# Local attention layers: probabilities scaled on GpSimd, a second buffer for the projection's weights, a new order of the work, and row norms moved into full attention

## The chip, the cores and the metric

The kernel runs on one core of a Trainium2 chip. The metric is the device time of one execution in microseconds. Its engines are TensorE (PE; PEld is its weight load), VectorE (DVE), ScalarE (ACT), GpSimd (POOL) and SyncE (SP), which issues nearly all DMAs.

## The reference, cut to what matters

Two residual blocks are computed on x of 16 x 256 x 128 in float32: a selective scan and an expert layer first, then full attention and six local layers. The change touches the second block, which is

```python
x = x + _L1_attn_ref(_layernorm(x), ...)        # full attention, 16 heads of 8
x = x + _L1_ffn_ref(_layernorm(x), ...)         # six local layers, without an outer norm of their own
def _L1_ffn_ref(x, ...):
    for i in range(6):
        x = attn_layer(shift_tokens(x), Wqkv[i], q_scale[i], k_scale[i], Wo[i]) + x
        x = ffn_layer(shift_tokens(x), ln_g[i], ln_b[i], W1[i], b1[i], W2[i], b2[i]) + x
    return x
```

`attn_layer` projects to queries, keys and values of 16 heads of 64, normalises q and k per head, rotates them, and lets each window of 32 rows look at itself and the window before it, by a softmax. `ffn_layer` is a layer norm, a projection to twice 341, a GELU gate and a projection back. `shift_tokens` delays half of the channels by one row.

## The kernel before, in words

All rows stay in SBUF as X, 128 partitions x 32 tiles x 128 (16 sequences of two tiles). The stages run one after the other, with a barrier between them: `selective_scan`, `expert_layer`, `full_attention`, `normalise_all`, `local_layers`, `add_and_store`.

**full_attention** (from L914) works item by item, an item being a sequence b. Its turns have 16 heads h; VectorE takes the row maxima of the scores of one head (`highest`, L1067) out of two PSUM banks ps_s in turn, and in two turns behind the last head of an item its rows are added into X (`add_out`, L1097 and L1100, at h = 10 of turn b + 2). SP copies the split queries and keys (`stack`). GpSimd splits them (`parts`).

**normalise_all** (from L2306) then takes the statistics of all 32 tiles (L115), the power -1/2 for all on GpSimd (L140), stores X to HBM in one DMA of 2 MB (L2317), waits for it, and writes the normalised rows over X (L2326). The stored rows are added again at the very end.

**local_layers** (from L1392) has 96 items n, layer n // 16 and sequence n % 16. Each engine has a list of steps for one turn, written out by hand in a function `turn(a, b, c, d)`: a is the newest item, b, c and d are the items one, two and three turns older. All 96 turns follow each other with nothing between layers. The steps of an item are:

- SP loads the shifted rows: xs for attention (`attention_rows`), xf for the feed-forward part (`ff_rows`, which waits for attention's add, x_attn); both end in L1577. `values_down` (L1594, L1595) copies the values one window down to Vs when all four value copies of the item are made.
- TensorE: `turn_x`, twelve `project(j)` (L1687: j = 6t + c for tile t; c = 0, 1 are queries, 2, 3 keys, 4, 5 values) in two banks ps_w, eight `turn_qk(t, c)` (L1697), two `scores(G)` (L1711, L1720) into the two banks ps_s, four `turn_probs(g)` (L1732, transposes of E), four `weigh(g)` (L1749), `out_proj` (L1764), `turn_normed` (L1775), three `gated(k)` (L1788), `ff_out` (L1801, L1804).
- ScalarE: `squares` (L1873), `values` (L1883), `keep_qk` (L1893, L1895), `expo(g)` (L1902), `keep_probs(g)` (two copies, L1913 and L1914), `outputs(g)` (L1923), `ff_input`, `gelu(k)`, `logs` and `roots`. Its table of functions is loaded four times a turn, twice by `tables_for_exp` (L1968).
- VectorE: `sum_squares` (L2030), `rotate` (L2043, L2045), and for each group g of probabilities `maxima` (L2053), `lower` (L2060), `sums` (L2069), `invert` (L2076) and `normalise` (L2083: E = ps_s x den); then `add_attention` (L2092), `ff_stats` (L2100 to L2106), `ff_norm` (L2114), `multiply(k)` (L2126), `add_ff` (L2134).
- GpSimd: `add` (L2228), `clamp`, `refine` (L2242 to L2248), `scale` (L2257), `ff_rstd` (L2265).

The lowering, the exponential and the sums work in place on ps_s, and `scores` of the next half waits until `normalise` has read the banks (norm_done). Wqkv has one buffer of 1536 columns x 2 halves. `load_qkv(l, k)` loads half k of layer l (768 KB, L1547) and waits until the last item of the layer before has projected all that this half serves; `next_qkv` calls it in the SP queue ahead of `attention_rows` and `ff_rows` of the same turn. The other weights (Wo, W1, W2) have two buffers; `load_later` fetches them after the fifth item of the layer before.

```python
def turn(l, k):
    i = l * SEQS + k
    values_down(i - 2, (k - 2) % 2)
    next_qkv(l, k - 2, 1)
    next_qkv(l, k - 1, 0)
    attention_rows(i, (k) % SEQS)
    ff_rows(i - 3, (k - 3) % SEQS)
```

## Time and profile before

| what | us |
|---|---|
| median of 3 runs | 4617.66 (4611.27 to 4621.48) |
| the profiled execution | 4610.12 |
| its span, first to last instruction | 4607.5 |
| full attention's last add into X begins at | 1220.21 |
| first load of the local layers is issued at | 1255.53 |
| last feed-forward add (L2134) begins at | 4590.7 |
| first load of `add_and_store` is issued at | 4592.45 |
| mean granted clock of TensorE | 0.962 of full speed |

Times in the trace are counted from the span's first instruction. A busy time is the time in which an engine has at least one instruction under way; a mean is that of one instruction, and successive instructions overlap a little, so that they follow each other more closely than their means. A gap in brackets is idle time of the engine just before the row, with what ended it; "issue" stands for a gap that nothing visible ends.

### The profile page before, as it was taken

What the parts mean: (1) busy time and instruction counts of PE and PEld (TensorE: products, weight loads), DVE (VectorE), ACT (ScalarE), POOL (GpSimd) and SP (SyncE); (2) the same over time, 40 slices, a digit from 0 to 9 for tenths busy, and PEclk for the clock granted to TensorE, in tenths of its full rate; (3) what the DMA queues carried; (4) which work ended last, traced back from release to release, by engine and by line L of the source; (5) the groups of instructions that cost most, each with busy time, mean ns of one, the idle gap of its engine ahead of it and who ended that gap; (6) DMA issues with size and microseconds to landing.
All of it is one profiled execution on the core that took longest, in us unless ns stands there. A gap on an engine that the chain in (4) does not pass through costs nothing. (4 is left out here: it accounts for less than half of the span.)

```text
span 4607.5 us, 147709 instructions
## 1 busy us (share of the span) xinstructions
PE 4151.5 (90%) x58824; PEld 3055.8 (66%) x58824; DVE 3684.9 (80%) x7093; ACT 3309.1 (72%) x6161; POOL 2551.7 (55%) x3050
## 2 busy tenths in 40 slices
PE   6888849499589999999999999999999999899996
PEld 4666636377447776777767777677767777677775
DVE  4999945466478888888878888788878888788884
ACT  5777713266367877888878888788878888788885
POOL 1777710311066665666656666566656666566662
PEclk8999969799799999999999999999999999999998
DMA  1000000233121111111112111121111211111111
GB/s 28 15 15 15 11 10 0 51 59 60 49 47 44 42 34 49 49 34 42 34 47 51 34 42 35 46 52 34 42 47 34 51 34 41 48 34 41 35 37 55
DMA packets 188686, 176.08 MB, mean 38 GB/s; under 512 B 130927, under 2 KB 171128, under 8 KB 177144
## 3 DMA queue, kind: packets, MB, share of 16 engines
q1 hardware_dynamic: 184952, 166.45, 15.1%
q8 instruction: 465, 7.62, 0.7%
q14 instruction: 197, 1.61, 0.1%
q10 hardware_dynamic: 3072, 0.40, 0.1%
HBM read 23.82 MB, written 4.20 MB: 6 GB/s over the span
## 5 line engine op out<-in xcount | busy, mean ns | idle before, releaser
L2228 POOL TENSOR_TENSOR l_qk<-l_qk,l_t 128x512 f32<-128x512 f32 x768 | 972.6, 1272 | 565.9 <-DVE l_t L2045 565.6
L1687 PE MATMUL l_ps_w<-l_Wqkv,l_sT 128*128 128x512 f32 x2304 | 1159.2, 612 | 25.9 <-DMA l_Wqkv<-in_w_qkv_dram 12.0
L2257 POOL TENSOR_TENSOR l_qk<-l_qk,l_rn 128x512 f32<-128x512 f32 x768 | 798.1, 1050 | 21.5
L1873 ACT ACTIVATE l_sq<-l_ps_w 128x512 f32<-128x512 f32 x768 | 460.3, 599 | 226.3 <-PE l_ps_w L1687 220.8
L1687 PEld LDWEIGHTS l_ps_w<-l_Wqkv,l_sT 128*128 128x128 f32 x2304 | 395.5, 192 | 255.9 <-issue 190.0
L2030 DVE TENSOR_REDUCE l_n<-l_sq 128x8 f32<-128x512 f32 x768 | 509.5, 674 | 67.4 <-ACT l_sq L1873 51.3
L1697 PE MATMUL l_ps_t<-ident,l_qk 128*128 128x128 f32 x3072 | 472.3, 276 | 10.3 <-POOL l_qk L2257 4.1
L1697 PEld LDWEIGHTS l_ps_t<-ident,l_qk 128*128 128x128 f32 x3072 | 355.4, 141 | 99.4 <-issue 76.0
L1749 PE MATMUL l_ps_o<-l_PTz,l_Vs 128*64 128x64 f32 x6144 | 404.9, 230 | 8.9 <-issue 7.5
L1749 PEld LDWEIGHTS l_ps_o<-l_PTz,l_Vs 128*64 128x64 f32 x6144 | 314.9, 138 | 124.6 <-ACT l_PTz L1914 78.4
L1749 PE MATMUL l_ps_o<-l_PTz,l_V 128*64 128x64 f32 x6144 | 386.9, 223 | 10.9 <-issue 10.7
L1764 PEld LDWEIGHTS l_ps_o<-l_Wo,l_oT 128*128 128x128 f32 x3072 | 358.0, 192 | 45.6 <-issue 45.6
L642 POOL TENSOR_TENSOR m_dBu<-m_Bs,m_du 128x512 f32<-128x512 f32 x256 | 324.9, 1276 | 99.7 <-ACT m_Bs L535 97.1
L1764 PE MATMUL l_ps_o<-l_Wo,l_oT 128*128 128x128 f32 x3072 | 358.7, 275 | 0.1
L1895 ACT COPY l_kT<-l_ps_t 128x512 f32<-128x512 f32 x384 | 224.1, 584 | 173.3 <-PE l_ps_t L1697 165.4
L1893 ACT COPY l_qT<-l_ps_t 128x512 f32<-128x512 f32 x384 | 224.7, 585 | 150.7 <-PE l_ps_t L1697 138.2
L1749 PEld LDWEIGHTS l_ps_o<-l_PTz,l_V 128*64 128x64 f32 x6144 | 317.5, 139 | 11.9 <-issue 11.9
L2069 DVE TENSOR_REDUCE l_den<-l_ps_s 128x8 f32<-128x512 f32 x384 | 263.6, 687 | 71.3 <-ACT l_ps_s L1902 64.3
L2043 DVE TENSOR_TENSOR l_qk<-l_ps_w,l_ownq 128x512 f32<-128x512 f32 x384 | 263.5, 686 | 70.3 <-ACT l_sq L1873 68.0
L1720 PE MATMUL l_ps_s<-l_kT,l_qT 64*32 64x64 f32 x24576 | 289.7, 225 | 31.9 <-issue 31.7
L577 DVE TENSOR_TENSOR_SCAN m_hs<-m_ps_dA,m_dBu 128x512 f32<-128x512 f32 x256 | 310.4, 1213 | 5.8 <-ACT m_ps_dA L543 5.7
L1720 PEld LDWEIGHTS l_ps_s<-l_kT,l_qT 64*32 64x32 f32 x24576 | 281.5, 105 | 47.7 <-issue 37.4
(284 smaller groups left out, 9508.3 us busy)
## 6 DMA issues: line engine op xcount, KB each, us to landing
l_Vs<-l_V SPq DMA_DIRECT2D x96, 768.0 KB, 5.4
l_Vs<-l_V SPq DMA_DIRECT2D x96, 128.0 KB, 5.3
l_Wqkv<-in_w_qkv_dram SPq DMA_DIRECT2D x12, 768.0 KB, 4.7
m_stack<-m_T SPq DMA_DIRECT2D x192, 32.0 KB, 1.9
a_qs<-a_qs SPq DMA_DIRECT2D x96, 64.0 KB
a_ks<-a_ks SPq DMA_DIRECT2D x32, 192.0 KB
l_xs<-X SPq DMA_DIRECT2D x96, 64.0 KB
l_xf<-X SPq DMA_DIRECT2D x96, 64.0 KB
```

Source lines behind the costliest of these rows:

```text
L577: nc.vector.tensor_tensor_scan(hs[k % 4][:, :, :].rearrange("p j l -> p (j l)"), ps_dA[k % 2][:, :], dBu[k % RING][:, :, :].rearrange("p j ...
L642: nc.gpsimd.tensor_tensor(dBu[k % RING][:, :, :], Bs[k % RING][:, :, :], du[g][:, :].unsqueeze(1).to_broadcast([P, NS, SEQ]), ALU.mult).th ...
L1687: nc.tensor.matmul(ps_w[j % 2][:, :], sT[:, t * P:t * P + P], Wqkv[:, c * CH:c * CH + CH], start=True, stop=True).then_inc(qkv_made, 1)
L1697: ins = nc.tensor.transpose(ps_t[:, x * P:x * P + P], qk[:, 4 * t + c, x * P:x * P + P], ident[:, :])
L1720: ins = nc.tensor.matmul(ps_s[hf][WIN * c:WIN * c + WIN, c0:c0 + 2 * WIN], qT[s][r:r + D, 4 * G + j, w * WIN:w * WIN + WIN], kT[s][r:r + D ...
L1749: ins = nc.tensor.matmul(ps_o[D * y:D * y + D, c0:c0 + P].rearrange("p (e o q) -> p e o q", e=2, o=2)[:, :, odd, :], (V if odd else Vs)[s] ...
L1764: ins = nc.tensor.matmul(ps_o[:, t * P:t * P + P], oT[:, j, t * P:t * P + P], Wo[:, half_l, j, :].rearrange("p a n -> p (a n)"), start=(j ...
L1873: nc.scalar.activation(sq[c % 2][:, :], ps_w[j % 2][:, :], ACT.Square).then_inc(sq_done, 1)
L2030: nc.vector.tensor_reduce(n2[:, t, HC * c:HC * c + HC], sq[c % 2][:, :].rearrange("p (h e) -> p h e", h=HC), AX_X, ALU.add).then_inc(n2_ma ...
L2069: nc.vector.tensor_reduce(den[g % 2][:, :], ps_s[g % 2][:, :].rearrange("p (h k) -> p h k", h=8), AX_X, ALU.add).then_inc(summed, 1)
L2228: nc.gpsimd.tensor_tensor(qk[:, 4 * t + c, :], qk[:, 4 * t + c, :], t2[c % 2][:, :], ALU.add).then_inc(roped, 1)
L2257: nc.gpsimd.tensor_tensor(v, v, rn[:, t, HC * c:HC * c + HC].unsqueeze(2).to_broadcast([P, HC, D]), ALU.mult).then_inc(scaled, 1)
```

## The change

Three things are done.

1. `normalise_all` is gone. `full_attention` gets the DRAM tensor `store` and takes, for each item, moments, variance, power, store and normalised rows inside its own turns: `moments` and `spread` of item b - 4 at h = 5 and 7, `norm_rows` of item b - 6 at h = 13, and what is left of the last four items behind the loop.
2. In the local layers, the lowering writes to E in SBUF, the exponential and the sums work on E, and `normalise` becomes a multiplication of E in place on GpSimd. `scores` waits for `lowered` instead of `norm_done`. The lowering takes over the wait until the transposes of E two groups before are made.
3. Wqkv gets two buffers. A whole layer (1.5 MB) is loaded in one DMA, after the fifth item of the layer before, ahead of `load_later`. `values_down` moves behind the two row loads in SP's turn. All four engines have a new order of steps.

```diff
 # full_attention
+    def keep(b):                                   # SP
+        sp.wait_ge(x_ready, b + 1)
+        need(sp, stored, 16 * b)
+        at = slice(b * TPS, b * TPS + TPS)
+        sp.dma_start(store[:, at, :], X[:, at, :]).then_inc(stored, 16)
-    for b in range(SEQS):
-        stack(b)
+    for b in range(SEQS + 4):
+        if b < SEQS:
+            stack(b)
+        if b >= 4:
+            keep(b - 4)
+    def inverse(b):                                # GpSimd, after parts(b + 7)
+        pool.wait_ge(var_ready, b + 1)
+        at = slice(b * TPS, b * TPS + TPS)
+        nc.gpsimd.tensor_tensor(scale[:, at], var[:, at], root[:, :], ALU.pow).then_inc(scale_ready, 1)
+    def moments(b):                                # VectorE
+        dve.wait_ge(x_ready, b + 1)
+        for t in range(TPS):
+            nc.vector.bn_stats(stats[:, b * TPS + t, :], X[:, b * TPS + t, :]).then_inc(bn_done, 1)
+    def spread(b):
+        dve.wait_ge(bn_done, TPS * (b + 1))
+        for t in range(b * TPS, b * TPS + TPS):
+            nc.vector.bn_aggr(mv[:, t, :], stats[:, t, :]).then_inc(aggr_done, 1)
+        dve.wait_ge(aggr_done, TPS * (b + 1))
+        nc.vector.tensor_scalar(var[...], mv[...], EPS, None, ALU.add).then_inc(var_ready, 1)
+    def norm_rows(b):
+        dve.wait_ge(scale_ready, b + 1)
+        dve.wait_ge(stored, 16 * (b + 1))
+        for t in range(TPS):
...
+            ins = nc.vector.tensor_scalar(X[:, at, :], X[:, at, :], mv[:, at, 0:1], scale[:, at:at + 1],
+                                          ALU.subtract, ALU.mult)
+        ins.then_inc(x_normed, 1)
...
+    for b in range(SEQS - 4, SEQS):
+        if b >= SEQS - 2:
+            moments(b)
+            spread(b)
+        norm_rows(b)
 # local_layers
-    Wqkv = sb("Wqkv", [P, 3 * INNER])
+    Wqkv = sb("Wqkv", [P, 2, 3 * INNER])
+    def load_qkv(l):
+        need(sp, qkv_made, 12 * SEQS * (l - 1))
+        sp.dma_start(Wqkv[:, bass.ds(l % 2, 1), :].rearrange("p a n -> p (a n)"),
+                     w_qkv[bass.ds(l, 1), :, :].rearrange("a c n -> c (a n)")).then_inc(wqkv_in, 16)
     def turn(l, k):
         i = l * SEQS + k
-        values_down(i - 2, (k - 2) % 2)
-        next_qkv(l, k - 2, 1)
-        next_qkv(l, k - 1, 0)
         attention_rows(i, (k) % SEQS)
         ff_rows(i - 3, (k - 3) % SEQS)
+        values_down(i - 1, (k - 1) % 2)
...
             if k == 4:
+                load_qkv(l + 1)
                 load_later(l + 1)
...
     def scores(G):
-        need(pe, norm_done, GROUPS * n + 2 * G)
+        need(pe, lowered, GROUPS * n + 2 * G)
...
     def lower(g):
+        need(dve, pt_turned, GROUPS * n + g - 1)
-        nc.vector.tensor_tensor(ps_s[g % 2] ..., ps_s[g % 2] ..., nmax ..., ALU.add).then_inc(lowered, 1)
+        nc.vector.tensor_tensor(E[g % 2] ..., ps_s[g % 2] ..., nmax ..., ALU.add).then_inc(lowered, 1)
...
+    def normalise(g):                              # GpSimd; VectorE's is gone
+        pool.wait_ge(inverted, GROUPS * n + g + 1)
+        probs = E[g % 2][:, :].rearrange("p (h k) -> p h k", h=8)
+        nc.gpsimd.tensor_tensor(probs, probs, den[g % 2][:, :].unsqueeze(2).to_broadcast([P, 8, 2 * WIN]),
+                                ALU.mult).then_inc(norm_done, 1)
```

The new orders, one turn each, steps of one item joined:

```python
# TensorE
b.turn_qk(0,3); c.weigh(0); b.turn_qk(1,0); b.project(11); d.turn_normed; a.turn_x; c.weigh(1); a.project(0)
b.turn_qk(1,1); a.project(1); d.gated(0); b.turn_qk(1,2); c.turn_probs(2); a.project(2); b.scores(0); c.weigh(2)
a.project(3); c.turn_probs(3); a.project(4); d.gated(1); c.weigh(3); a.project(5); b.turn_qk(1,3); a.project(6)
a.project(7); c.out_proj; a.turn_qk(0,0); a.project(8); a.project(9); b.turn_probs(0); d.gated(2); a.turn_qk(0,1)
b.scores(1); d.ff_out; a.turn_qk(0,2); b.turn_probs(1); a.project(10)
# ScalarE
b.keep_qk(0,2); c.keep_probs(1); b.keep_qk(0,3); c.outputs(0); b.keep_qk(1,0); b.values(1,4); a.channels
b.values(1,5); c.expo(2); d.ff_input; a.squares(0,0); b.keep_qk(1,1); a.squares(0,1); c.expo(3); c.outputs(1)
b.keep_qk(1,2); c.keep_probs(2); a.squares(0,2); d.gelu(0); c.outputs(2); a.squares(0,3); c.keep_probs(3)
tables_for_exp; b.expo(0); a.values(0,4); a.values(0,5); a.logs(0); c.outputs(3); a.roots(0); a.squares(1,0)
b.keep_qk(1,3); b.expo(1); a.squares(1,1); d.gelu(1); a.keep_qk(0,0); a.squares(1,2); a.squares(1,3)
b.keep_probs(0); d.gelu(2); tables_for_exp; a.logs(1); a.keep_qk(0,1); a.roots(1)
# VectorE
a.rotate(0,0); a.sum_squares(0,0); c.sums(3); a.sum_squares(0,1); a.rotate(0,1); c.invert(3); a.sum_squares(0,2)
a.rotate(0,2); b.maxima(0); d.multiply(0); b.lower(0); a.rotate(0,3); a.sum_squares(0,3); b.sums(0); b.invert(0)
b.maxima(1); b.lower(1); a.rotate(1,0); a.rotate(1,1); b.sums(1); a.sum_squares(1,0); a.sum_squares(1,1)
d.multiply(1); c.add_attention; a.sum_squares(1,2); a.sum_squares(1,3); a.rotate(1,2); d.multiply(2); b.invert(1)
c.ff_stats; a.rotate(1,3); d.add_ff; c.ff_norm; b.maxima(2); b.maxima(3); b.lower(2); b.lower(3); b.sums(2); b.invert(2)
# GpSimd
b.add(1,3); c.normalise(2); b.scale(1,3); a.add(0,0); c.normalise(3); a.add(0,1); a.add(0,2); a.clamp(0)
a.add(0,3); b.normalise(0); a.refine(0); a.scale(0,0); a.scale(0,1); a.add(1,0); a.scale(0,2); a.scale(0,3)
a.clamp(1); a.add(1,1); b.normalise(1); a.refine(1); a.scale(1,0); c.ff_rstd; a.scale(1,1); a.add(1,2); a.scale(1,2)
```

## Rows read from the trace of the kernel before

**Rows 1.** The page's first part: busy us, share of the span, instructions.
```profile
PE 4151.5 (90%) x58824; PEld 3055.8 (66%) x58824; DVE 3684.9 (80%) x7093; ACT 3309.1 (72%) x6161; POOL 2551.7 (55%) x3050
```

**Rows 2.** Tile X, feed-forward add: count, ns min/median/max, first and last start.
```profile
L2134 DVE TENSOR_TENSOR X<-X,l_ps_f x96: 408/410/422, 1391.9 to 4590.7; 128x256 f32<-128x256 f32 x96
```

**Rows 3.** Busy time by stretch; us, PE, PEld, DVE, ACT, POOL, clock; sum: boundaries.
```profile
2787.50:2852.90 65.40, 64.90 (x1069) 47.98 (x1068) 57.83 (x113) 54.51 (x99) 42.90 (x55) 1.00 0.16 39
...
1391.90:4520.20 3128.30, 3016.90 (x49154) 2227.41 (x49149) 2667.48 (x5153) 2513.44 (x4509) 1975.58 (x2485) 0.99 0.16 41
...
sum 386.80, PE 339.45 PEld 249.75 DVE 289.55 ACT 273.11 POOL 214.60; mean PE 67.89 PEld 49.95 DVE 57.91 ACT 54.62 POOL 42.92
```

**Rows 4.** TensorE's waits, 1392 to 4520: total us, times, longest.
```profile
PE l_ps_f L1775 <- DVE l_xn L2114: 41.3, 63, 6.7
PE l_ps_s L1720 <- issue: 27.6, 27, 3.4
PE l_ps_o L1749 <- issue: 18.2, 18, 1.9
```

**Rows 5.** Timelines of VectorE and SP at the handover: start, us, instruction.
```profile
1220.21 0.42 DVE L1100 TENSOR_TENSOR X<-X,a_bo 128x256 f32<-128x256 f32 x1
...
1255.53 0.70 SPq L1575 DMA_DIRECT2D l_xs<-X  x1
```

**Rows 6.** VectorE's groups (busy, mean ns), a stretch and a wait of attention.
```profile
L2326 DVE TENSOR_SCALAR X<-X,n_mean,n_rstd x32 | 8.6, 342 | 14.4 <-DMA store<-X 13.5 <-issue 0.9
...
L115 DVE BATCH_NORM_STATS2 stats_n<-X x32 | 7.6, 294 | 2.2 <-PEq L42 1.5 <-issue 0.7
...
1040.00:1145.00 105.00, 102.84 (x1256) 82.19 (x1255) 70.35 (x156) 63.94 (x140) 17.66 (x20) 1.00 0.38 60
...
PEld a_ps_s L1280 <- DVE a_nmax L1067: 10.7, 26, 0.4
```

**Rows 7.** The page's DMA issues: count, KB each, us to landing.
```profile
l_Wqkv<-in_w_qkv_dram SPq DMA_DIRECT2D x12, 768.0 KB, 4.7
```

**Rows 8.** Timelines of VectorE, SP and TensorE at the last layer boundary.
```profile
3968.74 0.41 DVE L2092 TENSOR_TENSOR X<-X,l_ps_o 128x256 f32<-128x256 f32 x1
...
3975.39 0.66 SPq L1575 DMA_DIRECT2D l_xf<-X  x1
...
3985.71 0.69 PE L1775 MATMUL l_ps_f<-ident,l_xn 128*128 128x128 f32 x2 [6.34 <-DVE l_xn L2114]
```

**Rows 9.** Groups of VectorE and GpSimd in the local layers: busy us, mean ns.
```profile
L2083 DVE TENSOR_TENSOR l_E<-l_ps_s,l_den 128x512 f32<-128x512 f32 x384 | 263.1, 685 | 7.1 <-DVE l_den L2076 0.5
...
L2257 POOL TENSOR_TENSOR l_qk<-l_qk,l_rn 128x512 f32<-128x512 f32 x768 | 798.1, 1050 | 21.5
...
L2114 DVE TENSOR_SCALAR l_xn<-l_xf,l_mv,l_rstd 128x128 f32<-128x128 f32 x192 | 91.2, 514 | 0.5 <-POOL l_rstd L2265 0.5
```

**Rows 10.** Timelines of TensorE, ScalarE and VectorE in a clean turn.
```profile
2831.60 0.58 ACT L1914 COPY l_PTz<-l_ps_p 64x512 f32<-64x512 f32 x1
...
2833.74 1.28 ACT L1968 ACT_TABLE_LOAD   x1
...
2836.69 1.03 PE L1788 MATMUL l_ps_f<-l_xnT,l_W 128*85 128x256 f32 x4
2837.56 1.88 PE L1687 MATMUL l_ps_w<-l_Wqkv,l_sT 128*128 128x512 f32 x4
...
2842.84 0.60 PE L1697 MATMUL l_ps_t<-ident,l_qk 128*128 128x128 f32 x4
2843.28 1.88 PE L1687 MATMUL l_ps_w<-l_Wqkv,l_sT 128*128 128x512 f32 x4
...
2844.01 0.41 DVE L2092 TENSOR_TENSOR X<-X,l_ps_o 128x256 f32<-128x256 f32 x1
...
2851.32 0.49 DVE L2100 BATCH_NORM_STATS2 l_stats<-l_xf 128x6 f32<-128x128 f32 x2 [2.27 <-DMA l_xf<-X]
...
2854.84 0.44 PE L1775 MATMUL l_ps_f<-ident,l_xn 128*128 128x128 f32 x2 [0.25 <-DVE l_xn L2114]
```

More of the change, by code:

```diff
@@ L911, in expert_layer, with full_attention @@
         sem.clear()
-def full_attention(nc, X, ident, w_q, b_q, w_k, b_k, w_v, b_v, w_o, b_o, table):
+def full_attention(nc, X, ident, w_q, b_q, w_k, b_k, w_v, b_v, w_o, b_o, table, store):
     H, D = 16, 8
@@ L1149, in _ @@
                                 add_out(b - 2)
-                dve.wait_ge(x_ready, SEQS)
+                        if b >= 4 and h == 5:
+                            moments(b - 4)
+                        if b >= 4 and h == 7:
+                            spread(b - 4)
+                        if b >= 6 and h == 13:
+                            norm_rows(b - 6)
+                for b in range(SEQS - 4, SEQS):
[3 more added lines that the diff above has]
+                    norm_rows(b)
+                dve.wait_ge(x_normed, SEQS)
             @block.scalar
@@ L1676, in project @@
                             pe.wait_ge(sT_ready, n + 1)
[L1677 to L1679 removed]
+                            pe.wait_ge(wqkv_in, 16 * (layer + 1))
                         if j < 2:
@@ L1815, in turn @@
                 def turn(a, b, c, d):
-                    b.project(10)
-                    b.turn_qk(1, 1)
+                    b.turn_qk(0, 3)
+                    c.weigh(0)
+                    b.turn_qk(1, 0)
                     b.project(11)
@@ L1822, in turn @@
                     a.project(0)
+                    b.turn_qk(1, 1)
                     a.project(1)
+                    d.gated(0)
+                    b.turn_qk(1, 2)
                     c.turn_probs(2)
-                    b.turn_qk(1, 2)
-                    d.gated(0)
                     a.project(2)
+                    b.scores(0)
                     c.weigh(2)
@@ L1830, in turn @@
                     c.turn_probs(3)
+                    a.project(4)
                     d.gated(1)
+                    c.weigh(3)
+                    a.project(5)
                     b.turn_qk(1, 3)
-                    b.scores(0)
-                    c.weigh(3)
-                    a.project(4)
-                    a.project(5)
-                    d.gated(2)
                     a.project(6)
@@ L1844, in turn @@
                     b.turn_probs(0)
+                    d.gated(2)
                     a.turn_qk(0, 1)
                     b.scores(1)
+                    d.ff_out()
+                    a.turn_qk(0, 2)
                     b.turn_probs(1)
-                    a.turn_qk(0, 2)
-                    d.ff_out()
-                    a.turn_qk(0, 3)
-                    b.weigh(0)
-                    a.turn_qk(1, 0)
+                    a.project(10)
                 items(pe, steps, turn)
@@ L2183, in turn @@
                     a.rotate(1, 2)
+                    d.multiply(2)
+                    b.invert(1)
+                    c.ff_stats()
                     a.rotate(1, 3)
-                    c.ff_stats()
+                    d.add_ff()
+                    c.ff_norm()
                     b.maxima(2)
-                    d.add_ff()
+                    b.maxima(3)
                     b.lower(2)
+                    b.lower(3)
+                    b.sums(2)
+                    b.invert(2)
                 nc.vector.memset(xs[0:1, 0, D:], 0.0).then_inc(edges, 1)
@@ L2292, in turn @@
                     a.clamp(1)
+                    a.add(1, 1)
+                    b.normalise(1)
+                    a.refine(1)
+                    a.scale(1, 0)
+                    c.ff_rstd()
+                    a.scale(1, 1)
+                    a.add(1, 2)
+                    a.scale(1, 2)
                 nc.gpsimd.memset(half[:, :], -0.5).then_inc(zeroed, 1)
@@ L2303, in local_layers @@
         sem.clear()
-def normalise_all(nc, X, store):
-    with ExitStack() as ctx:
-        mean = ctx.enter_context(nc.sbuf_tensor("n_mean", [P, TILES], F32))
-        rstd = ctx.enter_context(nc.sbuf_tensor("n_rstd", [P, TILES], F32))
-        stored = ctx.enter_context(nc.semaphore("n_stored"))
-        normed = ctx.enter_context(nc.semaphore("n_normed"))
-        layernorm_stats(nc, X, mean, rstd, "n")
-        with nc.Block() as block:
-            @block.sync
-            def _(sp):
-                sp.dma_start(store, X[:, :, :]).then_inc(stored, 16)
-            @block.vector
-            def _(dve):
-                dve.wait_ge(stored, 16)
-                with dve.Fori(0, TILES // 8) as r:
-                    for k in range(8):
-                        t = bass.ds(8 * r + k, 1)
-                        row = X[:, t, :].rearrange("p a c -> p (a c)")
-                        nc.vector.tensor_scalar(row, row, mean[:, t], rstd[:, t],
-                                                ALU.subtract, ALU.mult).then_inc(normed, 1)
-                dve.wait_ge(normed, TILES)
 def add_and_store(nc, X, store, out):
```

157 lines of the change are left out of this document (67 added, 90 removed).

## The prediction

> **What bounds the kernel now.** I read the page first: TensorE is busy for 90% of the span, VectorE for 80%, ScalarE for 72%, GpSimd for 55% [rows 1]. The local layers are most of it. Each item ends with one add into X at L2134; there are 96, from 1391.9 to 4590.7 us, so a turn takes (4590.7 - 1391.9) / 95 = 33.7 us [rows 2]. The table by stretches shows what a turn is made of: in two clean turns (65.40 us) TensorE is busy for 64.90, VectorE for 57.83, GpSimd for 42.90 [rows 3]. TensorE is the bound, so only its idle time, its waits and its clock can be won. Over the 92 turns from 1391.9 to 4520.2 it is busy for 3016.9 of 3128.3 us, and its three longest groups of waits are 41.3 us for VectorE's normed rows (L2114), and 27.6 and 18.2 us that no event ends ("issue") [rows 4]. Scores and weighing, where these two fall, are streams of small matmuls, and the change keeps all of them.
>
> **Handover.** Full attention's last add starts at 1220.21, the first load of the local layers (L1575) is issued at 1255.53: 35.3 us in which TensorE has nothing [rows 5]. In the new kernel moments, variance, store and normalising of items 0 to 11 lie inside attention. Behind the last add remain: the rows of items 12 and 13 (4 x 0.34), moments, two aggregates and a variance for items 14 and 15 (estimated at 2 x 1.1 with their waits: 0.29 for a moment, no more for each of the others), two powers on GpSimd with the way there and back (estimated at 1.0 each, the price of a GpSimd operation on 512 columns), the last rows (4 x 0.34) and the start of the next block (1.0, likewise) [rows 5, 6]. That is 1.4 + 2.2 + 2.0 + 1.4 + 1.0 = 8.0 us. The last store is 128 KB; the old one of 2 MB let VectorE wait for 13.5 us, the power on GpSimd included [rows 6]; a sixteenth lands beside the 8.0, or adds up to 4. Plus the last add itself and a barrier, 0.8: 35.3 - 8.8 = **-26.5** (bounds -20 and -29).
>
> **What attention pays.** 2 x 0.29 + 3 x 0.2 (estimated from the moments) + 2 x 0.34 = 1.9 us more of VectorE a turn, 12 times inside the loop. TensorE is busy for 102.84 of 105 us there, VectorE for 70.35, so a third of it is free; TensorE's loads wait for its maxima for only 10.7 us in 300 [rows 6]. But the score banks are two, and a piece of 0.5 to 0.7 us ahead of a maximum can reach TensorE. Bounds 0 and 12 x 1.9 = 23; near the low end, the row of the waits being the nearest: **+4**. SP's stores wait for an add of two turns ago, so nothing queues behind them but one issue a turn.
>
> **Start of the local layers.** The weights of layer 0 are one load of 1.5 MB ahead of the constants, no longer half of it. A load of half that size takes 4.7 us to land [rows 7], a fixed part included, so the second half in front adds up to 4.7 to the first projection and to VectorE's tables: **+4** (0 to 6).
>
> **Layer boundaries.** Here is most of the gain. SP loads half of the next weights only when the last item has projected, and xs and xf of that turn stand behind this wait in SP's queue. At the last boundary attention's add starts at 3968.74, but its xf is issued at 3975.39 instead of half a microsecond later; TensorE then stands still for 6.34 us before it can transpose the normed rows [rows 8]. After that comes the wait for the weights themselves. The ten turns at the five boundaries, two each, take 386.8 us [rows 3]. The other 82 take 3128.3 - 386.8 = 2741.5, or 33.43 each. So the boundaries cost 386.8 - 334.3 = 52.5 us. With a second buffer the load is issued after the fifth item, a layer ahead, and its condition was met 16 turns before. What can stay is some disturbance by 1.5 MB and the later weights in one go: eight issues on SP behind a shift of values, with xs next and xf only at the other end of the turn. **-50** (bounds -53 and -20).
>
> **The turn itself.** VectorE loses four multiplications of 0.69 us, GpSimd gets four like its own of 1.05 (L2257) [rows 9], 4.2 us a turn. In two clean turns it has 22.5 us free, so 11.2 in one [rows 3]: it goes from 21.5 to 25.7 of 32.7. The price is 1.5 times VectorE's in these rows. The Trainium skill (GPSIMD Engine Reference, Engine selection) speaks against the move: elementwise work with two inputs belongs on VectorE, as GpSimd is about 2 times slower (4497 against 2293 ns at 2048 columns). By that ratio the four would take 5.4 us instead of 4.2, and the sum would be the same, with 1.2 us less room on GpSimd.
>
> What TensorE gains is the small stop before the transpose of the normed rows: 41.3 us less the four long ones of about 6.4 leaves 15.7, some 59 times 0.27 [rows 4, 8]. I follow that chain in a clean turn, and the durations of this paragraph and the next are from it [rows 10]. The first work behind the output projection starts at 2842.84. VectorE adds at 2844.01, xf lands and its statistics start at 2851.32 (7.3 us), the transpose starts at 2854.84, 0.25 late. So the chain is 12.0 us and TensorE has 11.75 of work beside it. The new order puts gated(2) behind the projection (+0.87, from 2836.69 to 2837.56) and moves one transpose of four (0.44) past it: 12.2 us of work. On VectorE, between statistics and rows, stood a maxima, an add and a lowering; now a rotation, which is two operations of that shape, and the add: equal. Before attention's add stand sums(1), two sums of squares and multiply(1), which waits for ScalarE's gelu(1) behind squares(1,1) and a table load (0.6, 1.28 and half a microsecond of gelu, 2.4 us, square and gelu taken as the copy of 0.58) while the projection of 32 matmuls runs; VectorE's next item in the old turn was no earlier. The stop goes: **-16** (bounds -25 and +10).
>
> Elsewhere I laid the four new orders side by side; the closest place is weigh(3). From the end of project(3) TensorE has a transpose of four, a projection and a gated product (0.44 + 0.86 + 0.87 = 2.2 us); ScalarE has a square, begun some 0.2 later, of which 0.5 passes before its successor starts, and two copies of 0.58, 1.9 us: 0.3 to spare. project(6) has 0.4, behind the same copies, a table load (1.28), an exponential and a copy.
>
> Scores now wait for lowered, not for the multiplication: that only frees them. Exponential and sums read E in SBUF instead of PSUM; the work stays 128x512: nothing. The last three turns keep their chain: nothing.
>
> **Sum.** -26.5 + 4 + 4 - 50 - 16 = -84.5. The profiled execution took 4610.1 (span 4607.5 and 2.6 around it): 4525.6. The median of the runs, 4617.66, stands 7.5 above it; of that I take a third and forecast **4528**.
>
> **Rivals.**
> 1. The small stop stays, or another of its size comes (weigh(3), project(6)). For it: margins of some tenths, and l_xn takes 0.51 us here against 0.34 for the same operation on 128x128 where GpSimd rests [rows 6, 9], so a fuller GpSimd may stretch it more. Time 4528 + 16 = 4544; 20%. The Trainium skill (SBUF — State Buffer, Who interferes with whom) has VectorE's tensor_scalar share a port pair with GpSimd, the later one blocking for the whole instruction; the stretched row agrees. By that rule alone this rival would be the likelier one.
> 2. Slower than before: GpSimd, in order, becomes late. normalise(2) is second in its queue and waits for invert(2), and every add and scale of the item stands behind; if the transpose of probabilities finds it one such operation (1.05 us) late beyond its margin, each turn pays it: 92 x 1.05 = 97, so 4528 + 16 + 97 = 4641. It decides against the kernel from (68.5 + 9) / 92 = 0.84 us a turn. Against it: 11.2 us free. 5%.
> 3. The issue stops (46 us in the two rows) shift with the new order, since scores(0) now comes 4 us earlier and falls on other transfers: two thirds of them (30 us) less or more, 4498 or 4558; 8% and 7%.
> 4. Attention pays nearly in full: +17, 4545; 7%.
> 5. The larger load only moves the boundary stop: xf late once a layer as now, 5 x 10, 4578; 6%. It would mean that the buffer does not do what it says.
> 6. Something that I did not see leaves it within 0.2% (9 us, about what a measurement of this kernel can tell from none): 2%.
> The forecast itself has 45%.
>
> **Range.** 4485 to 4572: it holds the forecast, rivals 1, 3 and 4 and their sums with the bounds; it leaves out 2, 5 and 6 and a tail. Faster by over 0.2%: 92%; within it: 3%; slower: 5%.
>
> **What would show it.** First l_xs issued 8 to 9 us after attention's last add instead of 35; all pairs of turns near 65 to 67 us, none at 75 or more; the wait of L1775 for l_xn down from 41.3 to below 10, and none for l_Wqkv behind layer 0; GpSimd's normalise at 1.05 us, 384 times; issue stops at scores and weighing near 46 us. I am wrong if TensorE waits for l_E (rival 2), if l_ps_o or l_ps_w wait for ScalarE in each turn (rival 1), or if attention grows by more than a few us.

## The result, and the profile after

The changed kernel takes 4590.2 us (median; 4581.3 to 4600.5) beside 4619.6 us (4611.3 to 4627.1) of the kernel before on the same chip: a ratio of 0.9938, 95% interval 0.991 to 0.9965. On another chip the ratio was 0.9962 (0.9949 to 0.9976). It is faster by 0.4 to 0.6%, where 2% was forecast: 4528 us, range 4485 to 4572. The profiled execution is the slowest of its four, 4600.5 us, with a span of 4598.6 against 4607.5 before. So these two traces differ by 8.9 us, and that is what the rows below have to explain.

The page's busy line and the 96 adds that end the items:

```profile
PE 4145.4 (90%) x58824; PEld 3039.6 (66%) x58824; DVE 3522.8 (77%) x6750; ACT 3334.3 (73%) x6161; POOL 2948.6 (64%) x3449
...
L2172 DVE TENSOR_TENSOR X<-X,l_ps_f x96: 410/411/421, 1371.6 to 4582.3; 128x256 f32<-128x256 f32 x96
```

The load moved as the diff says: VectorE from 3684.9 to 3522.8 us, GpSimd from 2551.7 to 2948.6 [rows 1]. The first item now ends 20.3 us earlier, the last only 8.4: the 95 turns between them take 3210.7 us, 11.9 more than before [rows 2].

**The handover did what was forecast.** VectorE's and SP's timelines (start us, us, instruction):

```profile
1225.79 0.42 DVE L1123 TENSOR_TENSOR X<-X,a_bo 128x256 f32<-128x256 f32 x1
...
1233.95 0.71 SPq L1623 DMA_DIRECT2D l_xs<-X  x1
```

From attention's last add to the first load of the local layers 8.2 us pass, where it was 35.3 [rows 5]. Attention's last add itself is 5.6 us later than before; 2.0 of these had passed before attention began (its first statistics start at 809.3 us, not 807.3).

**The boundaries did, too.** Busy time by stretch (us; PE, PEld, DVE, ACT, POOL; clock, DMA share, GB/s): first a pair of undisturbed turns, then the 92 turns, then the sum over the five pairs of turns at the boundaries:

```profile
3185.30:3251.50 66.20, 64.67 (x1070) 47.69 (x1068) 54.41 (x105) 54.93 (x99) 51.03 (x63) 1.00 0.16 38
...
1371.60:4512.20 3140.60, 3005.71 (x49130) 2208.41 (x49129) 2511.48 (x4785) 2537.20 (x4509) 2350.92 (x2853) 1.00 0.16 41
...
sum 338.60, PE 325.27 PEld 238.91 DVE 272.83 ACT 275.18 POOL 255.24; mean PE 65.05 PEld 47.78 DVE 54.57 ACT 55.04 POOL 51.05
```

The five pairs fell from 386.8 to 338.6 us [rows 3], 48.2 less. The loss is in all other turns: the 82 of them take 3140.6 - 338.6 = 2802.0 us, 34.17 each, against 33.43 before; 0.74 more, times 82, is 60.5. And 60.5 - 48.2 = 12.3 is the difference of the two windows of 92 turns (3140.6 and 3128.3). Even an undisturbed turn is longer, 33.1 us against 32.7. What TensorE waits for there (us in total, times, longest):

```profile
PE l_ps_f L1821 <- DVE l_xn L2152: 67.5, 91, 0.8
PE l_ps_o L1795 <- issue: 32.1, 24, 4.4
PE l_ps_s L1766 <- issue: 28.7, 26, 3.4
PE l_ps_w L1732 <- issue: 3.9, 1, 3.9
```

Before, the wait for `l_xn`, the normed rows of the feed-forward part, was 41.3 us in 63 times, of which four long ones at boundaries made 25.6 and the rest 15.7 [rows 4]. The long ones are gone, as forecast. The small one, which was to vanish, is there in 91 of 92 turns and is three times as long, 0.74 us. That is 51.8 us more than 15.7, most of the 60.5. The stops in issue are no cause of that size: the three rows here sum to 64.7 us and smaller ones bring them to 66.7; before, they were 59.2, the 45.8 of [rows 4], 2.1 and 1.4 at two more lines and

```profile
PE l_ps_p L1732 <- issue: 6.4, 5, 1.4
PE l_ps_t L1697 <- issue: 3.5, 3, 1.5
```

**Why the rows are late.** The timelines of VectorE, GpSimd and TensorE in one turn, around the transpose of the rows:

```profile
3184.66 0.68 DVE L2091 TENSOR_TENSOR l_t<-l_ps_w,l_crossk 128x512 f32<-128x512 f32 x1
3185.26 0.41 DVE L2172 TENSOR_TENSOR X<-X,l_ps_f 128x256 f32<-128x256 f32 x1
3185.59 1.65 DVE L2152 TENSOR_SCALAR l_xn<-l_xf,l_mv,l_rstd 128x128 f32<-128x128 f32 x2
3187.16 1.27 DVE L2099 TENSOR_REDUCE l_nmax<-l_ps_s 128x8 f32<-128x512 f32 x2
...
3184.20 0.72 POOL L2306 TENSOR_TENSOR l_rstd<-l_var,l_half 128x2 f32<-128x2 f32 x1 [0.58 <-DVE l_var L2144]
3184.89 1.04 POOL L2290 TENSOR_TENSOR l_qk<-l_qk,l_rn 128x512 f32<-128x512 f32 x1
3185.89 1.26 POOL L2261 TENSOR_TENSOR l_qk<-l_qk,l_t 128x512 f32<-128x512 f32 x1
...
3187.30 0.44 PE L1821 MATMUL l_ps_f<-ident,l_xn 128*128 128x128 f32 x2 [0.77 <-DVE l_xn L2152]
```

Two operations on 128x128 take 1.65 us. Read the ends: the first takes 0.42 us and ends at 3186.01, just behind the end of GpSimd's scaling at 3185.93; the second takes 1.30 us and ends at 3187.24, just behind the end of GpSimd's next addition at 3187.15, which began at 3185.89 without a gap. The same look at a turn of the kernel before:

```profile
2853.84 0.95 DVE L2114 TENSOR_SCALAR l_xn<-l_xf,l_mv,l_rstd 128x128 f32<-128x128 f32 x2
...
2853.17 1.28 POOL L2228 TENSOR_TENSOR l_qk<-l_qk,l_t 128x512 f32<-128x512 f32 x1
2854.59 1.10 POOL L2257 TENSOR_TENSOR l_qk<-l_qk,l_rn 128x512 f32<-128x512 f32 x1
```

There the first row operation (0.69 us, to 2854.53) also ended just behind a GpSimd operation (2853.17 + 1.28 is 2854.45), but GpSimd's next one, which scales what this one had added, began only at 2854.59, and the second row operation slipped in with 0.34 us. The new order has an independent pair there, scaling and addition, and no gap.

These two turns are no exceptions. Before, 91 of the 96 pairs of row operations read 0.7 and 0.3 us; in the changed kernel 91 of 96 read 0.4 and 1.3. And of the changed kernel's 192 row operations 186 last over 0.38 us: each of them ends 81 to 86 ns behind the end of a GpSimd operation (before, 95 of 192, at 82 to 87 ns). The group as a whole:

```profile
L2152 DVE TENSOR_SCALAR l_xn<-l_xf,l_mv,l_rstd 128x128 f32<-128x128 f32 x192 | 156.1, 852 | 1.0 <-POOL l_rstd L2306 1.0
```

The theory (P) is a lock: an operation of this form does not run while one of GpSimd's does.

**Stops in issue.** TensorE and SP in one of four turns of 38 to 40 us:

```profile
3019.16 1.66 PE L1766 MATMUL l_ps_s<-l_kT,l_qT 64*32 64x64 f32 x128
3025.19 0.34 PE L1795 MATMUL l_ps_o<-l_PTz,l_Vs 128*64 128x64 f32 x4 [4.37 <-issue]
...
3015.51 1.61 SPq L1601 DMA_DIRECT2D l_Wqkv<-in_w_qkv_dram  x1
3017.52 3.45 SPq L1612 DMA_DIRECT2D l_Wo<-in_l_wo_dram  x4
```

Stops of 3.3 to 4.4 us without a releaser stand 5 to 10 us behind four of the five loads of 1.5 MB inside the layers, and TensorE's granted clock is half for 3.4 to 6.8 us behind each. The theory (L) is that the load lengthens a stop that comes anyway, at each of these two lines every three to four turns.

The trace says more of these stops. The DMA part of its page has a queue of instructions, 465 packets of 16 KB:

```profile
q8 instruction: 465, 7.62, 0.7%
```

Between 1400 and 4500 us TensorE has 49 stops in issue of 0.6 us or more, and each ends 1.2 to 1.7 us behind the landing of one of these packets; a moment picked at random lies 0 to 9 us and more behind one, in the median 4.0. In the kernel before the same holds for all 38. In the three long stops of this stretch, and in no other, the packet starts only 0.6 to 1.7 us after the stop has begun. So the stops look like TensorE waiting for its next instructions, whose packet a large load can make late; no run here changes these packets, so that is read from times alone.

### The profile page after: what moved, and what is told of

Same layout as the page of the kernel before. It is cut to its first block and busy times, and to the rows that moved or that the text cites. A ratio compares the mean times of both kernels' runs of the same rounds, so it can differ in the third digit from the quotient of the medians.

```text
span 4598.6 us, 147524 instructions
## 1 busy us (share of the span) xinstructions
PE 4145.4 (90%) x58824; PEld 3039.6 (66%) x58824; DVE 3522.8 (77%) x6750; ACT 3334.3 (73%) x6161; POOL 2948.6 (64%) x3449
## 5 line engine op out<-in xcount | busy, mean ns | idle before, releaser
L1732 PE MATMUL l_ps_w<-l_Wqkv,l_sT 128*128 128x512 f32 x2304 | 1192.4, 613 | 16.8 <-DVE l_t L2091 8.1
L2290 POOL TENSOR_TENSOR l_qk<-l_qk,l_rn 128x512 f32<-128x512 f32 x768 | 792.6, 1042 | 29.3 <-POOL l_qk L2261 0.4
L2298 POOL TENSOR_TENSOR l_E<-l_E,l_den 128x512 f32<-128x512 f32 x384 | 400.2, 1042 | 271.4 <-DVE l_den L2123 271.0
L1919 ACT ACTIVATE l_sq<-l_ps_w 128x512 f32<-128x512 f32 x768 | 458.9, 597 | 142.6 <-PE l_ps_w L1732 137.7
L1743 PEld LDWEIGHTS l_ps_t<-ident,l_qk 128*128 128x128 f32 x3072 | 370.8, 141 | 197.0 <-issue 162.7
L1732 PEld LDWEIGHTS l_ps_w<-l_Wqkv,l_sT 128*128 128x128 f32 x2304 | 364.0, 191 | 142.6 <-issue 78.5
L2116 DVE TENSOR_REDUCE l_den<-l_E 128x8 f32<-128x512 f32 x384 | 262.6, 684 | 118.4 <-ACT l_E L1948 109.0
L2089 DVE TENSOR_TENSOR l_qk<-l_ps_w,l_ownq 128x512 f32<-128x512 f32 x384 | 264.5, 689 | 78.1 <-ACT l_sq L1919 68.9
L2089 DVE TENSOR_TENSOR l_qk<-l_ps_w,l_ownk 128x512 f32<-128x512 f32 x384 | 263.1, 685 | 68.9 <-ACT l_sq L1919 66.9
```

The source lines that it names most:

```text
L1732: nc.tensor.matmul(ps_w[j % 2][:, :], sT[:, t * P:t * P + P], Wqkv[:, half_l, c * CH:c * CH + CH].rearrange("p a n -> p (a n)"), start=Tru ...
L1743: ins = nc.tensor.transpose(ps_t[:, x * P:x * P + P], qk[:, 4 * t + c, x * P:x * P + P], ident[:, :])
L1919: nc.scalar.activation(sq[c % 2][:, :], ps_w[j % 2][:, :], ACT.Square).then_inc(sq_done, 1)
L2089: nc.vector.tensor_tensor(qk[:, 4 * t + c, :].rearrange("p (h e) -> p h e", h=HC), ps_w[j % 2][:, :].rearrange("p (h e) -> p h e", h=HC), ...
L2290: nc.gpsimd.tensor_tensor(v, v, rn[:, t, HC * c:HC * c + HC].unsqueeze(2).to_broadcast([P, HC, D]), ALU.mult).then_inc(scaled, 1)
L2298: nc.gpsimd.tensor_tensor(probs, probs, den[g % 2][:, :].unsqueeze(2).to_broadcast([P, 8, 2 * WIN]), ALU.mult).then_inc(norm_done, 1)
```

## The experiments

Three groups of four, each on one chip with its own runs of the kernel before (4610.5, 4607.5 and 4607.6 us). Ratios are to those.

| run | median us | ratio | 95% interval |
|---|---|---|---|
| after_again | 4590.3 | 0.9962 | 0.9949 to 0.9976 |
| rows_before_scale | 4529.6 | 0.9822 | 0.9809 to 0.9835 |
| load_in_six | 4581.0 | 0.9944 | 0.9930 to 0.9957 |
| buffers_alone | 4569.3 | 0.9909 | 0.9894 to 0.9924 |
| handover_alone | 4582.4 | 0.9937 | 0.9924 to 0.9950 |
| rows_first_before | 4588.4 | 0.9946 | 0.9932 to 0.9959 |
| probs_before_add | 4499.7 | 0.9761 | 0.9746 to 0.9776 |
| old_order_three | 4516.1 | 0.9798 | 0.9784 to 0.9811 |
| probs_on_vector | 4700.6 | 1.0202 | 1.0188 to 1.0216 |
| probs_on_vector_rows | 4601.1 | 0.9981 | 0.9971 to 0.9991 |
| load_six_probs_first | 4493.0 | 0.9754 | 0.9740 to 0.9767 |
| load_two_turns_later | 4499.7 | 0.9766 | 0.9753 to 0.9780 |

**The changed kernel again** (after_again).

> The changed kernel once more, on the chip of the next three runs, so that they can be set against it. Before: 4619.6 us, changed: 4590.2 us. Every theory expects 0.991 to 0.9965 of the kernel before, and the two new patterns again: in an ordinary turn of the local layers a stop of TensorE of 0.77 us ahead of the transpose of ff_norm's rows, and four turns of 38 to 40 us just after the loads of the projection's weights are issued (39.4, 40.2, 39.4 and 38.1 us).

4590.3 us, 0.9962. The stop ahead of the transpose is there (68.5 us, 91 times), and so are the turns of 40.1, 39.4 and 38.2 us at the third to fifth load; the first, 39.4 us in the other trace, is 34.4 here. So the long stops do not come at every load.

**GpSimd waits for the rows** (rows_before_scale). The wait is new; everything else is the changed kernel.

```diff
+                    def rows_made():
+                        if live:
+                            pool.wait_ge(xn_ready, n + 1)
...
                     c.ff_rstd()
+                    c.rows_made()
                     a.scale(1, 1)
```

> The changed kernel, and GpSimd waits until VectorE has written ff_norm's rows (l_xn) before it scales the logits of the last set. Theory P (the two operations that write the rows, 514 ns each before and 852 now, are held up because GpSimd's scaling of 1.04 us, at 3184.9 us, now falls on them): the two together fall from 1.64 to below 1.1 us, TensorE's stop ahead of the transpose from 0.77 to 0.1 us or less, an ordinary turn from 33.15 to 32.4 to 32.6 us, and the time by 96 x 0.5 to 0.7 us, 48 to 67 us: 4523 to 4542 us, a ratio of 0.98 to 0.984 to the kernel before. Theory P' (the rows are late because of the order of VectorE's own work, the wait for the transfer of l_xf among it): the rows stay at 1.3 us or more or the stop at 0.5 us or more, and the time stays within 10 us. Theory P'' (GpSimd has no time left: its scaling, put off by 0.8 us, makes VectorE's exponentials late): the stop ahead of the transpose goes and comes back of the same size ahead of the weighing or the turning of probabilities, time within 15 us.

60.7 us less than the changed kernel on the same chip, by the medians (the trace is of its slowest run, 4544.4 us). VectorE and GpSimd at the same place, the turn's pair by stretch, and the waits:

```profile
3115.74 0.60 DVE L2152 TENSOR_SCALAR l_xn<-l_xf,l_mv,l_rstd 128x128 f32<-128x128 f32 x2
3116.25 1.28 DVE L2099 TENSOR_REDUCE l_nmax<-l_ps_s 128x8 f32<-128x512 f32 x2
...
3116.42 1.05 POOL L2290 TENSOR_TENSOR l_qk<-l_qk,l_rn 128x512 f32<-128x512 f32 x1 [1.35 <-DVE l_xn L2152]
3117.43 1.27 POOL L2261 TENSOR_TENSOR l_qk<-l_qk,l_t 128x512 f32<-128x512 f32 x1
...
3148.90:3214.30 65.40, 64.75 (x1070) 47.84 (x1069) 52.44 (x105) 55.55 (x99) 51.25 (x62) 1.00 0.16 39
...
PE l_ps_p L1778 <- POOL l_E L2298: 28.3, 87, 0.6
```

The pair of rows takes 0.60 us in place of 1.65, and VectorE's next reduction starts 0.5 us behind the rows' start instead of 1.6. Up to 4450 us TensorE's waits have no row for `l_xn` any more. Theory P holds and P', a matter of VectorE's own order, falls: nothing on VectorE was moved. P'' holds in part: of the 68.5 us of the old stop 28.3 came back as a wait of 0.33 us for the probabilities, because GpSimd, late by the wait, scales them late.

**The same wait in the kernel before** (rows_first_before).

```diff
                     d.ff_rstd()
+                    d.rows_made()
                     b.add(1, 2)
```

> The kernel before, with one wait more: GpSimd goes on with the rotary additions only when ff_norm's rows are written. Before, the first of the two row operations takes 0.68 us, which ends where GpSimd's addition of 1.27 us ends, and the second 0.34 us, in the gap to the next. Theory P: both take 0.34 us, the stop of 0.66 us ahead of the transpose shrinks by 0.35 us in the 63 turns that have it, and the time falls by 15 to 30 us, a ratio of 0.9935 to 0.997. Rival: the first is slow for a reason of its own, or GpSimd's delay of 0.7 us a turn makes the keys late: within 8 us of before, or slower.

0.9946, 19 us by the medians and 25 by the ratio, as P expects. The rows of all 96 items, as a group of VectorE's, and the wait:

```profile
L2114 DVE TENSOR_SCALAR l_xn<-l_xf,l_mv,l_rstd 128x128 f32<-128x128 f32 x192 | 57.1, 340 | 0.5 <-POOL l_rstd L2265 0.5
...
PE l_ps_f L1775 <- DVE l_xn L2114: 25.8, 7, 6.3
```

340 ns where the mean was 514 [rows 9] and 852 in the changed kernel, and the wait has only its long stops at boundaries left. The lock had cost the kernel before as well.

**The second buffer alone** (buffers_alone): the kernel before with two buffers for `Wqkv`, the load and the one wait of the changed kernel, and the old order.

> The kernel before with only the second buffer for the projection's weights, loaded in the fifth turn of each layer. The prediction priced the boundary between layers at 50 us of the whole: by that the ratio is 0.989 (50 us less). If the load brings its stops of some 24 us with it (theory L), 26 us less, 0.9944. If neither, because the boundary was covered by the stop at ff_norm's rows, within 8 us of before. The pair of turns at a boundary should fall from 77.3 us to 65.5 to 68 in either of the first two.

0.9909, 41 us less. The pairs of turns at the boundaries take 68.9, 67.4, 66.1, 68.9 and 66.5 us, 337.8 in all, 49.0 less than before. Its longest stop in issue is 2.3 us. The load of 1.5 MB thus brings no long stop by itself, and the kernel before has one of 3.4 us without such a load [rows 4].

**The handover alone** (handover_alone): full attention of the changed kernel, local layers of the kernel before.

> The kernel before with the rows normalised and stored inside full attention, and its local layers as they were. The prediction's terms: 26.5 us less at the handover, 4 more inside attention, 22 to 23 less in all, a ratio of 0.995. The rival that attention pays in full gives 0.9985 or more; a ratio near 0.9938, the whole of the change's gain, would mean that the local layers' own changes are worth nothing together. Theory P (the rows of ff_norm are held up by GpSimd) expects no change in the stop ahead of their transpose here: 0.4 to 0.7 us a turn in two turns of three, as before.

0.9937, 25 us less by the medians, 29 by the ratio, where 22 to 23 were forecast; attention hides most of the 23 us of work that it was given. Its stop for the rows is that of the kernel before. The two sound parts together would thus give 66 to 70 us, and the whole change gave 18 to 29. The rest of it, the new order with the multiplication on GpSimd, cost some 37 to 52.

**Handover, buffer and wait in the old order** (old_order_three).

> The kernel before with three things and no more: the handover inside attention, the second buffer for the projection's weights, and GpSimd's wait for ff_norm's rows. The probabilities stay on VectorE and the order of the steps stays the old one. If the parts add up (22 to 27 us, 41 as measured in buffers_alone, 15 to 30), 78 to 98 us less than before: 4512 to 4532 us, a ratio of 0.979 to 0.983, level with rows_before_scale (0.9822); the new order and the multiplication on GpSimd are then worth nothing by themselves. If they are worth 0.3 us a turn or more, this run is at 0.985 or above.

0.9798, 91 us less: the parts add up (25 to 29, 41, and 19 to 25). It is also below rows_before_scale, whose interval begins at 0.9809. With the rows free, the new order is not yet worth anything there.

**The probabilities ahead of an addition** (probs_before_add): rows_before_scale, and at the head of GpSimd's turn

```diff
-                    b.add(1, 3)
                     c.normalise(2)
+                    b.add(1, 3)
```

> The run rows_before_scale with one step moved on GpSimd: the scaling of the probabilities of the third group goes ahead of the rotary addition of 1.27 us at the head of the turn. In rows_before_scale TensorE waits 0.33 us in 88 turns, 29.6 us in all, for those probabilities, which are ready to be scaled at 3119.8 us and start at 3121.1. Expected if that wait is all that the wait for the rows had cost: it goes, 20 to 30 us less than rows_before_scale, a ratio of 0.976 to 0.978, and an ordinary turn of 32.4 us in place of 32.7. Rival (the addition put off by 1 us is itself awaited, by the turning of the last keys): within 8 us of rows_before_scale, with a stop for l_qk in place of that for l_E.

0.9761, 108 us less than before and, by the ratios, 28 less than rows_before_scale. The wait for `l_E` is gone, and two undisturbed turns (TensorE's busy time behind the length) read:

```profile
3252.20:3316.50 64.30, 64.30 (x1069) 47.72 (x1067) 52.38 (x105) 54.90 (x99) 51.12 (x62) 1.00 0.16 39
```

TensorE has no idle time left in them, where it had 1.53 us in the changed kernel. Here, and in the two runs built on it, the new order with the multiplication on GpSimd pays: 17 us more than old_order_three.

**The multiplication back on VectorE** (probs_on_vector): the changed kernel and its order, with

```diff
                         nc.vector.reciprocal(den[g % 2][:, :], den[g % 2][:, :]).then_inc(inverted, 1)
+                        dve.wait_ge(inverted, GROUPS * n + g + 1)
+                        nc.vector.tensor_tensor(probs, probs, ..., ALU.mult).then_inc(norm_done, 1)
```

and GpSimd's `normalise` taken out; then the same with the wait for the rows (probs_on_vector_rows).

> The changed kernel with the multiplication of the probabilities back on VectorE, behind the inverse of their sums, and all else, the new order too, as changed (0.9938 to 0.9962). If moving the multiplication pays, this is slower: VectorE has four more instructions of 0.69 us a turn, 57 us busy of 33 at most in two turns, and the rows of ff_norm come later by what lies ahead of them. If it was the multiplication on GpSimd that pushed its scaling onto the rows, the rows take less than 1.64 us here and the time falls by up to 40 us. If the new order alone did it, rows and time stay as in the changed kernel, within 10 us.

> The run probs_on_vector with GpSimd's wait for ff_norm's rows. Against rows_before_scale (0.9822) and probs_before_add (0.9761) it prices the multiplication on GpSimd by itself, with the rows free in each. If the multiplication on GpSimd pays, the ratio here is above 0.9822 (a new stop of 0.3 us a turn is 28 us, 0.988); if it only moved work, it is at 0.976 to 0.982; the rows take 0.34 us each in either case.

(The 57 us of the first expectation mean VectorE's busy time in a pair of turns, and should have been 60: 54.4 and eight times 0.69. It measured 62.7; most of the rest is explained below.) The first is at 1.0202, the slowest of all; the second at 0.9981, 100 us better. Their pairs of turns and waits, and the first run's multiplications:

```profile
3274.10:3344.30 70.20, 66.03 (x1068) 47.86 (x1068) 62.67 (x113) 55.21 (x99) 43.09 (x55) 1.00 0.15 36
...
L2126 DVE TENSOR_TENSOR l_E<-l_E,l_den 128x512 f32<-128x512 f32 x384 | 426.5, 1111 | 13.2
...
PE l_ps_f L1821 <- DVE l_xn L2156: 65.2, 86, 0.8
PE l_ps_w L1732 <- DVE l_t L2091: 58.4, 107, 1.1
```

```profile
3251.40:3319.50 68.10, 65.30 (x1068) 48.23 (x1068) 59.93 (x113) 55.31 (x98) 44.09 (x54) 1.00 0.15 37
...
PE l_ps_w L1732 <- DVE l_t L2091: 58.7, 100, 1.1
```

With the multiplication on VectorE the rows still take long (852 to 856 ns), so it was the new order that laid them on GpSimd's operations, not the multiplication. With the rows free, the multiplication on GpSimd is worth 0.9981 - 0.9822 = 0.0159, 73 us, against this multiplication on VectorE, behind which TensorE waits for the rotated halves.

But this is not the multiplication of the kernel before. That one read the scores in PSUM and took 685 ns [rows 9]; this one reads `E` in SBUF, and takes 1111 ns in the mean, from 691 to 1761. It is held up like the rows: in probs_on_vector all 190 that are issued while a long GpSimd operation (over 0.9 us) has 0.29 us or more to go take 0.84 us or more, and of the 194 others all but one (0.76) take 0.69. Of the 73 us an unknown part is this hold-up, some 0.42 us x 384 = 161 us of VectorE's time. What a multiplication on VectorE out of PSUM would cost in the new order was not run.

The wait for the rows is worth 100 us in this pair, more than the stop of 65.2 us ahead of the transpose shows. VectorE's time in the rows falls from 156.1 to 57.4 us, 98.7 less; the sizes agree, but that VectorE bounds both runs is only argued.

**The load in six pieces** (load_in_six): column pieces of 256 KB, one a turn.

> The changed kernel with the load of the projection's weights (1.5 MB in one transfer, in one turn with the later weights) cut into six column pieces, one a turn in the six turns behind the later weights. Theory L (the four stops of 3.3 to 4.4 us in TensorE's issue, at 1385, 2477, 3025 and 3571 us, and the half clock of 3.4 to 6.8 us behind each, come from the large transfer, 4 to 10 us after its issue): the four turns of 38 to 40 us fall to 33 to 34.5, and the time by 20 to 25 us, to 4565 to 4570 us. Rival (such stops in TensorE's issue come anyway and only fell there, or the later weights alone bring them): the total of stops over 2 us without a releaser stays at 25 us or more, and the time within 8 us.

0.9944, 9 us less than after_again by the medians, where 20 to 25 were expected; the intervals of the two overlap. The long stops did shrink, from 4.5, 3.8 and 3.2 us to 2.3, 2.0 and 1.8, 5.4 us together, but the clock of the whole is hardly different (0.970 and 0.969), so what the half clock had seemed to cost isn't won. On top of probs_before_add (load_six_probs_first):

> The run probs_before_add (0.9761, with long stops in issue of 3.7, 4.3 and about 2 us and three turns of 37.6, 35.7 and 38.8 us) with the projection's weights loaded in six pieces. Theory L: 9 to 15 us less, a ratio of 0.973 to 0.9745, no stop in issue above 2.5 us. Rival: within 4 us.

0.9754 against 0.9761: 3 us by the ratios, 7 by the medians of two chips, not told apart by the intervals, though no stop is above 2.3 us. Theory L had expected 9 to 15. Then the load whole, two turns later (load_two_turns_later):

> The run probs_before_add with the projection's weights loaded whole, two turns later in each layer, the later weights where they were. In buffers_alone the same load of 1.5 MB lay two or three turns off a stop in TensorE's issue (these come every three to four turns) and none was longer than 2.3 us; in the changed kernel each load came in the turn of such a stop, and it grew to 3.3 to 4.5 us. If only the meeting counts, the long stops go here without cutting the load: a ratio of 0.973 to 0.975. If a load of this size always lengthens the next stop, or the new place meets one too, long stops of 3 us or more stay: 0.9755 to 0.9775.

0.9766. TensorE's issue waits with the load as in probs_before_add, and with it moved:

```profile
PE l_ps_o L1795 <- issue: 30.1, 24, 4.3
PE l_ps_s L1766 <- issue: 21.4, 23, 1.6
PE l_ps_w L1732 <- issue: 3.7, 1, 3.7
```

```profile
PE l_ps_o L1797 <- issue: 34.5, 23, 3.8
PE l_ps_s L1768 <- issue: 27.7, 25, 3.4
PE l_ps_w L1734 <- issue: 1.5, 1, 1.5
```

The long stops moved with the load: 3.8 us at 1444, 3.4 at 1975 and at 3569, ending 8 to 10 us behind three of the five loads (1433.9, 1966.1, 3559.4), where no long one was before; that of 3.7 us at 2432 is 1.5 now, that of 4.3 us at 2963 is 2.6. So a load of 1.5 MB does lengthen a stop that it meets; moving it by two turns only met others. That TensorE's issue stops at all because its instructions come late is read from the times of their packets, above, and no run tests it.

## Why the prediction was wrong

**The step that failed** is the term of -16 us, the stop ahead of the transpose, in the prediction's paragraph on the turn: "On VectorE, between statistics and rows, stood a maxima, an add and a lowering; now a rotation, which is two operations of that shape, and the add: equal. [...] The stop goes: -16". The count of work up to the rows was right: from the statistics' start to the rows' start pass 2.56 us (3183.03 to 3185.59), and before 2.52. The start of the chain was right as well: from 3174.45, where the first work behind the output projection starts, to the transpose at 3187.30 TensorE has 12.1 us of work and 0.77 of stop; 12.2 were forecast. But the rows themselves were taken at their old length. They went from two times 514 to two times 852 ns, because of what GpSimd has in its queue behind the power that releases them: a scaling and an addition without a gap, where an addition and its own scaling had stood. The term was -16 and measured +52 in the same wait, 68 us apart; the forecast misses the median by 62. With GpSimd held until the rows are written, the wait goes and the time falls by 61 us.

By the traces the sum was 4525.6 and the profiled execution took 4600.5 us: of these 75 us 68 are this term and 7.5 the stops in issue, which the sum kept as they were (rival 3 allowed for 30); what is left of the other terms nearly cancels.

**The evidence was on the table.** The first rival was built on it: 514 ns against 342 where GpSimd rests. It was priced at 16 us, the size of the stop that was there, and had a 20% chance. What was missing is that 514 was a mean of 0.68 and 0.34: one operation that waited for the end of a GpSimd operation and one that found a gap of 0.14 us, in 91 of 96 items. Whether the second finds the gap again is not for a mean to say: if it doesn't, it waits for a whole GpSimd operation of 1.27 us in place of 0.35, 0.92 us more a turn, 88 over 96 items. With that price the rival would have read 4544 to 4632 us, and the slow side would have had a chance to match. Measured were 1.65 instead of 0.95 for the pair. The Trainium skill (SBUF — State Buffer, Who interferes with whom) says just this of VectorE's operations that use the pair of ports to SBUF shared with GpSimd, tensor_scalar among them: whoever issues first keeps the pair for the whole instruction. The runs agree: 335 to 346 ns for each row operation from 1400 to 4400 us in the three runs with GpSimd held (the two with its wait and probs_before_add), up to 1.3 us beside it. The prediction cited the rule and then priced it by the average row.

**Handover -26.5 and attention +4:** right. -27.1 between the two events, and 25 to 29 us less for both terms by the run of it alone, where they sum to 22.5. From attention's first statistics to its last add pass 412.9, 413.0 and 416.0 us in the three traces with the old attention, and 413.3 to 418.9 in the eleven with the new one, median 414.4; so +4 is inside what these traces show, and cannot be told from +1.

**Start of the local layers +4:** measured +1.3 from the first load to the first feed-forward add (136.4 to 137.7 us), and -0.4 in after_again: near nothing, at the lower bound of 0.

**Boundaries -50:** right in the pairs (-48.2; -49.0 with the buffer alone), a little large in the time (41 us). "Some disturbance" by the larger load was allowed for, and is there: stops up to 4.4 us in the changed kernel, worth some 9 us by the load in pieces, which is not clear of the noise.

**GpSimd:** 384 multiplications of 1042 ns, 1.05 forecast; in the changed kernel TensorE waits for no probabilities, so the rival that GpSimd becomes late failed. Nor did weigh(3) or project(6) wait for ScalarE, for which 0.3 and 0.4 us to spare had been worked out.

**The sum without the failed term.** rows_before_scale takes 4529.6 us, the forecast's 4528 nearly to the microsecond, but on a chip whose kernel before is 7 us below the forecast's starting point (0.9822, where 4528 meant 0.9806), and with a wait of 28 us for `l_E` in it that the forecast doesn't have; the agreement is part chance.

The best kernel of the series is the change with the wait for the rows, the probabilities ahead of the addition and the load in pieces, 4493.0 us, 0.9754; of the last of the three no effect is shown.

## What to carry to other kernels

Where an operation's mean lies above that of the same shape elsewhere, look at single instances and at what the neighbour engine has running when they end: a mean can hide one that waits for a lock and one that does not. When an order is changed, compare not only what stands ahead of an operation on its own engine but what the other engine runs during it. A wait that makes an engine with slack hold still for 1.35 us a turn was worth 60 us here, and what it makes late is then read from the next row of waits. And when an operand moves from PSUM to SBUF, look again at what VectorE does with it beside GpSimd: the multiplication took 0.69 us out of PSUM and 1.11 in the mean out of SBUF.

## What the runs showed of the hardware

VectorE's row operation (tensor_scalar, float32, SBUF to SBUF, 128x128) takes 335 to 346 ns with GpSimd held still and up to 1.31 us beside GpSimd's tensor_tensor in SBUF; the 186 stretched ones of the changed kernel all end 81 to 86 ns behind a GpSimd operation. With two GpSimd operations back to back the second row operation did not get in between them; with 0.14 us between them it did, and the GpSimd scaling beside it took 1.10 us where others take 1.04.

VectorE's tensor_tensor with `E` and the inverted sums both in SBUF (128x512) takes 0.69 us, and up to 1.76 when issued behind a GpSimd operation; in probs_on_vector_rows GpSimd's additions, 1.27 us elsewhere, take up to 1.79. VectorE's reductions of `l_E`, which also read SBUF, stay at 674 to 689 ns in the changed kernel, though 280 of the 384 are issued while a long GpSimd operation has over 0.2 us to go. So not every form is held up.

All 49 stops of 0.6 us or more in TensorE's issue (1400 to 4500 us) end 1.2 to 1.7 us behind the landing of a 16 KB packet of instructions.
